# Last layer norm of a sandwich block: half of the statistics as activation sums, all of them in stages

**Profile.** One profiled execution on the slowest core, in us unless ns is written; L12 is line 12 of the kernel. 1 busy time (PEld: TensorE's weight loads), 2 busy tenths in 40 slices (PEclk: granted clock), 3 DMA queues, 4 the chain that ended last, 5 costly groups with the idle time before them and its releaser, 6 DMA issues. The chain is left out here.

```text
span 1456.7 us, 21291 instructions; the slowest of 8 cores (1427.2 to 1456.7 us)
## 1 busy us (share of the span) xinstructions
PE 1348.7 (93%) x7216; PEld 634.4 (44%) x7216; DVE 615.2 (42%) x1235; ACT 288.2 (20%) x423; POOL 238.6 (16%) x245
## 2 busy tenths in 40 slices
PE   3789999988899999999999999999999997999983
PEld 2334455533444444454444444444444443444431
DVE  5531277864322224422253535244244441253557
ACT  4544311120122121021101010111211111201122
POOL 5430012353000001000101010100010232032236
PEclk9889999999999999999999999999999998999997
DMA  7820344479422119411756567390295999476235
GB/s 207 256 77 1 55 168 155 166 154 243 85 80 72 65 66 192 69 65 65 165 110 149 112 115 146 75 207 23 72 173 89 174 210 215 134 156 116 88 116 188
DMA packets 46223, 184.80 MB, mean 127 GB/s; under 512 B 6208, under 2 KB 6208, under 8 KB 38592
## 3 DMA queue, kind: packets, MB, share of 16 engines
q0 software_dynamic: 18464, 103.05, 36.2%
q1 hardware_dynamic: 27680, 80.72, 16.4%
HBM read 203.61 MB, written 55.75 MB: 178 GB/s over the span
## 5 line engine op out<-in xcount | busy, mean ns | idle before, releaser
L329 PE MATMUL ob<-sall,SG 128*128 128x512 bf16 x1024 | 234.4, 386 | 14.9 <-DVE acc L890 6.8
L890 DVE TENSOR_TENSOR acc<-acc,ob 128x512 f32<-128x512 f32 x288 | 186.9, 687 | 7.6 <-PE ob L329 6.5
L329 PEld LDWEIGHTS ob<-sall,SG 128*128 128x128 bf16 x1024 | 101.0, 99 | 141.4 <-issue 25.4
L280 POOL DMA_DIRECT2D eall<-we x48 | 25.7, 557 | 765.5 <-PE h1pb L329 764.5
L329 PE MATMUL ob<-eall,GT 128*128 128x512 bf16 x592 | 135.3, 382 | 0.0
L850 DVE TENSOR_TENSOR SG<-sg,h2pb 128x512 bf16<-128x512 f32 x64 | 44.0, 688 | 199.5 <-PE h2pb L329 189.2
L329 PE MATMUL h1pb<-n2fm,sall 128*128 128x512 bf16 x512 | 122.7, 383 | 0.0
L329 PE MATMUL h1pa<-n2fm,sall 128*128 128x512 bf16 x512 | 120.9, 379 | 0.9 <-DVE SG L850 0.9
L329 PE MATMUL h2pb<-n2fm,sall 128*128 128x512 bf16 x512 | 121.1, 379 | 0.0
L329 PE MATMUL h2pa<-n2fm,sall 128*128 128x512 bf16 x512 | 120.9, 379 | 0.0
L329 PE MATMUL avp<-n1tm,pt 128*128 128x512 bf16 x512 | 118.9, 377 | 0.0
(11 more groups left out here) (137 smaller groups left out, 1410.7 us busy)
## 6 DMA issues: line engine op xcount, KB each, us to landing
eall<-we POOLq DMA_DIRECT2D x48, 1024.0 KB, 20.9
ys<-ysb SPq DMA_DIRECT2D x37, 512.0 KB, 2.7
xr<-x SPq DMA_DIRECT2D x32, 512.0 KB, 4.9
sall<-ws POOLq DMA_DIRECT2D x10, 1536.0 KB, 38.6
xst<-xs SPq DMA_DIRECT2D x39, 260.0 KB, 2.7
ys<-zrow SPq DMA_DIRECT2D x16, 512.0 KB, 10.3
x2s<-x2t SPq DMA_DIRECT2D x16, 512.0 KB, 2.9
x2r<-x2s SPq DMA_DIRECT2D x16, 512.0 KB, 4.3
```

Of the source, the lines that this page charges most:

```text
L280: E(eng, lambda e, o=out_ap, i=in_ap, ss=s: e.dma_start(out=o, in_=i).then_inc(ss, 16))
L329: return lambda e: e.matmul(out, lhsT, rhs, start=start, stop=stop, skip_group_check=True)
L890: bank_free[k] = put("vector", lambda e, a=a, k=k: e.tensor_add(a, a, ob[k][:]), "dve")
```

**Timings so far.**

| | before |
|---|---|
| measured, median of 3 | 1464.23 us (1463.53 to 1467.92) |
| profiled execution's own time | 1458.29 us |
| its span, slowest core | 1456.7 us (cores: 1427.2 to 1456.7) |
| PE busy over the span | 1348.7 us (93%) |
| VectorE / ScalarE / GpSimd busy over the span | 42% / 20% / 16% |
| 1432 to 1457 us: busy PE / VectorE / ScalarE / GpSimd | 5.35 / 17.60 / 7.35 / 14.87 us |
| 1432 to 1457 us: granted clock | 0.74 |

**Task.**

```python
def _layernorm(x, axis=-1, eps=1e-5):
    m = jnp.mean(x, axis=axis, keepdims=True)
    v = jnp.var(x, axis=axis, keepdims=True)
    return (x - m) / jnp.sqrt(v + eps)
...
# _L0_attn_ref: softmax((x*w_lhs) @ (x*w_rhs).T) @ x, per sequence
# _L0_ffn_ref: shared MLP (hidden 4096) plus 2 of 8 experts (hidden 1024)
shared = jax.nn.silu(xf @ shared_w1.T) * (xf @ shared_w2.T) @ shared_w3.T
...
x = x + _layernorm(_L0_attn_ref(_layernorm(x), w_lhs, w_rhs))
x = x + _layernorm(_L0_ffn_ref(_layernorm(x), ...))
```

**Patch.** Tiles 0 and 2 of every block get their statistics from two ScalarE activations that accumulate along the row: one sums `acc`, the other sums the squares of `acc` minus the mean; both write their elementwise result to the unused `ysb`. Tiles 1 and 3 (in the last block the third and fourth, and the first and second on ScalarE) keep the statistics on VectorE. For the first three blocks, five hooks per block replace four, with sums, squares, roots and outputs of different tiles in each; the last block gets four stages, one after each tile's accumulation, which also take the hooks still left. The negated mean moves from `final_out` to the statistics. The loop that emptied the hooks ahead of the last `p2` is gone.

```diff
--- before.py
+++ after.py
@@ -191,6 +191,7 @@
     bns = [sb_seq(f"bns{b}", [P, 12], F32) for b in range(2)]
 
     mv, vpe, rstd, nmr, bnst = mv2, ve2, r2, nm2, bns
+    sums, sqs = vey, d2y
     assert pp <= ARENA_B, f"persist overflow {pp}"
 
     class Ps:
@@ -855,6 +856,13 @@
         return tv
 
     rel_act = []
+
+    def then(*fs):
+        def f():
+            for g, a in fs:
+                g(*a)
+        return f
+
     add_tok = {}
     last_p1 = [None]
 
@@ -889,10 +897,16 @@
                 else:
                     bank_free[k] = put("vector", lambda e, a=a, k=k: e.tensor_add(a, a, ob[k][:]), "dve")
                 add_tok[(u, ti)] = bank_free[k]
-            if u == NSU - 1 and tb < 3:
-                hooks.append(lambda ti=ti: final_stats(ti))
-            elif u == NSU - 1:
-                final_stats(ti)
+            if u == NSU - 1 and tb == 3:
+                final_stage(tt)()
+        if u == NSU - 1 and tb < 3:
+
+            i = 4 * tb
+            hooks.extend([then((act_sum, (i,)), (dve_stats, (i + 1,))),
+                          then((act_square, (i,)), (act_sum, (i + 2,))),
+                          then((act_root, (i,)), (act_square, (i + 2,)), (final_out, (i + 1,))),
+                          then((dve_stats, (i + 3,)), (act_root, (i + 2,)), (final_out, (i,))),
+                          then((final_out, (i + 2,)), (final_out, (i + 3,)))])
         SG_free[b] = t
         return t
 
@@ -1151,12 +1165,6 @@
 
         loop("sync", sp_turn)
 
-    def then(*fs):
-        def f():
-            for g, a in fs:
-                g(*a)
-        return f
-
     def zeros():
 
         wt("gpsimd", state["tab"])
@@ -1215,22 +1223,50 @@
         yk_tok[i] = gather(i, 1)
 
 
-    def final_stats(i):
+    def root(i, t):
+        wt("gpsimd", t)
+        state[("rstd", i)] = put("gpsimd", lambda e: e.tensor_tensor(
+            rstd[:, i:i + 1], vpe[:, i:i + 1], mhalf[:], ALU.pow), "pool")
+
+    def dve_stats(i):
         b = i % 2
         a = acc[i]
         V(lambda e: e.drain(), False)
         V(lambda e: e.bn_stats(bnst[b][:, 0:6], a[:, 0:512]), False)
         V(lambda e: e.bn_stats(bnst[b][:, 6:12], a[:, 512:1024]))
         V(lambda e: e.bn_aggr(mv[:, 2 * i:2 * i + 2], bnst[b][:]))
+        V(lambda e: e.tensor_scalar(nmr[:, i:i + 1], mv[:, 2 * i:2 * i + 1], -1.0, None, ALU.mult), False)
+        root(i, put("vector", lambda e: e.tensor_scalar(
+            vpe[:, i:i + 1], mv[:, 2 * i + 1:2 * i + 2], float(EPS), None, ALU.add), "dve", drain=True))
+
+    def act_sum(i):
+
+        wt("scalar", add_tok[(NSU - 1, i)])
+        state[("sum", i)] = put("scalar", lambda e: e.activation(
+            ysb[:], acc[i][:], ACT.Identity, accum_out=sums[:, i:i + 1]), "act", drain=True)
+
+    def act_square(i):
+        wt("vector", state[("sum", i)])
         t = put("vector", lambda e: e.tensor_scalar(
-            vpe[:, i:i + 1], mv[:, 2 * i + 1:2 * i + 2], float(EPS), None, ALU.add), "dve")
-        wt("gpsimd", t)
-        state[("rstd", i)] = put("gpsimd", lambda e: e.tensor_tensor(
-            rstd[:, i:i + 1], vpe[:, i:i + 1], mhalf[:], ALU.pow), "pool")
-        if i > 0:
-            final_out(i - 1)
-        if i == NT - 1:
-            final_out(i)
+            nmr[:, i:i + 1], sums[:, i:i + 1], -1.0 / D, None, ALU.mult), "dve", drain=True)
+        wt("scalar", t)
+        state[("sq", i)] = put("scalar", lambda e: e.activation(
+            ysb[:], acc[i][:], ACT.Square, bias=nmr[:, i:i + 1], accum_out=sqs[:, i:i + 1]), "act", drain=True)
+
+    def act_root(i):
+        wt("vector", state[("sq", i)])
+        root(i, put("vector", lambda e: e.tensor_scalar(
+            vpe[:, i:i + 1], sqs[:, i:i + 1], 1.0 / D, float(EPS), ALU.mult, ALU.add), "dve"))
+
+    def final_stage(tt):
+
+        i = NT - 4
+        left = hooks.pop(0) if hooks else then()
+        return [then((act_sum, (i,)), (left, ())),
+                then((act_sum, (i + 1,)), (left, ()), (act_square, (i,))),
+                then((act_square, (i + 1,)), (dve_stats, (i + 2,)), (act_root, (i,))),
+                then((dve_stats, (i + 3,)), (act_root, (i + 1,)),
+                     *[(final_out, (k,)) for k in range(i, NT)])][tt]
 
     def x2_load(i):
         if i < NX2:
@@ -1242,7 +1278,6 @@
         b = i % 4
         wt("vector", state[("rstd", i)])
 
-        V(lambda e: e.tensor_scalar(nmr[:, i:i + 1], mv[:, 2 * i:2 * i + 1], -1.0, None, ALU.mult))
         t = put("vector", lambda e: e.scalar_tensor_tensor(
             nmr[:, i:i + 1], nmr[:, i:i + 1], rstd[:, i:i + 1], shift[:, i:i + 1], ALU.mult, ALU.add), "dve")
         wt("scalar", t)
@@ -1321,8 +1356,6 @@
         if u < NEXP:
             expert(u, pending)
             pending = None
-    while hooks:
-        hooks.pop(0)()
     pending()
 
     for i in range(NT - 4, NT):
```

**Estimate beforehand.** TensorE should bound the stage but loses time to other engines' fixed orders, with VectorE pacing the last block. Gains of 2 (last wait), 3 (earlier boundaries) and 2 to 3 us (last block) sum to about 7: 1457 us, between 1452 and 1462.5.

**Outcome.** Change in run time: -0.43%.

The changed kernel took 1458.79 us (median of 9 runs, 1456.14 to 1462.03), the kernel before 1464.79 us (median of 9 runs, 1460.38 to 1500.01). The ratio is 0.9957 with a 95% interval of 0.9939 to 0.9976: 6.3 us less, between 3.5 and 8.9. The ratio compares fast runs alone and leaves out the one slow run, of 1500.01 us.

The account below looks back on a forecast made before the run.

Parts of the forecast that it names:

- the first term: Start of the last block's ob products: TensorE's wait of 4.1 us falls to about 2, a gain of 2 us.
- the two others: Two earlier block boundaries: 3 us net gain; last block, first ob product to the end: 2 to 3 of 27 us.
- the ring at the last boundary: Last piece: a 1.24 us output activation precedes Silu, awaiting a scale made after the SG product; TensorE sits 4.09 us.
- 6.8 us of waits for accumulations: Four p2 starts or bank reuses wait for VectorE's accumulations; some 4 us go at the two earlier boundaries, 3 net.
- a piece's Silu would wait only for ScalarE's own work: With statistics and outputs pieces apart, each Silu waits for at most two ScalarE activations of 1.24 us.
- the 2 to 3 us in the last block: Half the statistics leave VectorE, but GpSimd gets five additions of 2.34 us with roots behind: 2 to 3 us gained.
- roots behind a backlog: Last block: roots of tiles 12 and 13 behind GpSimd's additions lengthen it 8 us, about 1467.5 us; slower by over 0.3%: 0.06.

**Why the prediction was right in its total and wrong in two of its parts.**

The time was forecast 7 us lower, at 1457 in a range of 1452 to 1462.5; it is 1458.79, and the ratio of 0.9957 (0.9939 to 0.9976) is a gain of 6.3 us. The forecast was a sum of three terms: 2 us at the start of the last block's ob products, 3 at the two boundaries before it, 2 to 3 inside the last block. The traces show 2.4, 1.7 and 0.1 to 0.3, about 4.3 in all. So the first term held, the two others were too large, and that the measured 6.3 came so near to 7 is luck as far as the traces tell. 4.3 us alone would be 0.29% of the time, just under the 0.3% that the forecast called faster.

**The main cause.** TensorE waits less for VectorE at the block boundaries ahead of the last block's products. (The ob products are those with w3, which VectorE adds to the accumulators; they can start only when the SG products, VectorE's products of a piece's Silu and h2, are made, and their second half only when VectorE has emptied the banks.) From the end of the first block's ob products to the last block's first one, TensorE took 4.1 us less on cores at like clock (72.3 to 68.2 us, and 74.0 to 69.8). Its waits there give the same: the start of the last block's ob products fell from 4.09 to 1.71 us, a bank reuse in the third block from 2.72 to 2.12, one in the second from 1.78 to 1.66, and a wait of 0.94 for an SG product is gone, 4.04 in all. In the last block, from its first ob product to the end of the span, the eight cores gained 0.1 to 0.3 us. So about 4.3 us of the measured 6.3 are seen in the two traces, and this lies within the interval of 3.5 to 8.9.

**Right: the ring at the last boundary.** The prediction said that an output activation stands ahead of the next Silu on ScalarE and waits for a scale that VectorE makes behind the SG product. Before, the last Silu started 4.40 us after the h1 products of its piece were issued; after, 1.99 us. The forecast for the wait of TensorE behind it was "about 2" from 4.1, and it measured 1.71.

**The first step that failed: at the two earlier boundaries.** The forecast read 6.8 us of waits for accumulations, put them down to the same ring and let some 4 of them go, 3 net. Of the 6.8, 2.3 lay inside the last block, where TensorE did not set the pace; their going was worth nothing. Of the 4.50 at the two earlier boundaries only 0.72 went (1.78 to 1.66 and 2.72 to 2.12). With the wait of 0.94 for an SG product, which had not been counted, the gain at like clock was 1.7. What failed is the step that a piece's Silu would wait only for ScalarE's own work. At these two boundaries the new order still puts an output activation ahead of the Silu, and its scale behind a tile's statistics on VectorE, which stand behind an SG product. The changed kernel at the third block's products:

```profile
1406.29 1.24 ACT L1285 ACTIVATE osb<-acc,nm,r 128x1024 f32<-128x1024 f32 x1 [3.74 <-DVE nm L1281]
1407.44 0.57 ACT L842 ACTIVATE sg<-h1pa 128x512 f32<-128x512 f32 x1
...
1408.18 0.69 DVE L851 TENSOR_TENSOR SG<-sg,h2pa 128x512 bf16<-128x512 f32 x1 [2.04 <-ACT sg L842]
1408.78 1.43 DVE L1281 SCALAR_TENSOR_TENSOR nm<-nm,r,shift 128x1 f32<-128x1 f32 x2
1410.14 3.06 DVE L898 TENSOR_TENSOR acc<-acc,ob 128x512 f32<-128x512 f32 x5
```

The SG product starts 3.8 us after the first ob product, where it was 5.8 before. But the scales of two outputs, 1.43 us, now stand between it and the accumulations, which before followed it at once; so the accumulations come only 0.6 us sooner, and that is the 0.60 that the wait fell. At the second block's products the SG product comes 1.47 us sooner, the two scales take 1.44, and the wait fell by 0.12.

**The clock made the boundaries look larger on the slowest core.** From the end of the first block's ob products to the last block's first one the slowest core, core 5 in both profiles, gained 5.89 us and not 4.1. The second half of the third block's ob products took it 6.16 us for 20 matmuls before and 4.48 after, which is 1.7 us of the 5.89. In the kernel before the granted clock was 0.50 from 1407.9 to 1409.9 us, the lower of the two levels (1.2 GHz), and 1.00 again from 1410.2; in the changed kernel it was 1.00 throughout. TensorE had stood idle 2.72 and 2.12 us just before these products. But the clock fell there on 5 of 8 cores before and on 4 of 8 after, so with these gaps it is nearly as likely in either kernel. What makes up the rest between the 4.3 us of the traces and the 6.3 measured, this or spread upstream, is not settled; the slowest core's own span lay between 1454.6 and 1460.5 us in the nine runs of the changed kernel. The Trainium skill, "TensorE: Matmul & The Clock Gate", section "What's actually happening", says that the gate passes pulses by how busy the array was recently; the cores agree in that the fall comes behind an idle gap, and show that a gap of 2.1 or 2.7 us can go either way.

**The second step that failed: the 2 to 3 us in the last block.** The forecast expected them from half of the statistics leaving VectorE, less the roots that queue behind GpSimd's additions. VectorE was busy 7.9 us less (22.56 to 14.65), and the last accumulation ended 13.3 us after the first ob product where it had been 19.2. All of it was given back behind that point: 11.0 us from the last accumulation to the end became 16.7. Three things are seen in the rows:

- The outputs of all four tiles are issued behind the last tile's statistics. Tile 12's residual addition starts 17.7 us after the block's first ob product (1445.20 less 1427.51); in the kernel before, it started 15.6 us after it (1442.17 less 1426.55), although its accumulation ended later there. Output work that used to be spread between accumulations is bunched at the end.
- Tiles 12, 13 and 14 are added on GpSimd, one behind the other, 7.94 us. At the forecast's 2.34 each they would be 7.0; the last one took 3.3.
- The store of tile 15 is issued behind that of tile 14, and tile 14 is now the last to be added (1453.14, the end of the span 4.4 us later). Before, tile 14 was added by 1452.42 and tile 15 by 1453.50, and the span ended 3.2 us later. So the final additions end 25.6 us after the first ob product against 27.0, and 1.2 of these 1.3 us are lost again behind them. There the last two stores are now issued one right behind the other, and the slowest store takes 3.5 to 3.6 us to land on the eight cores where it took 2.8 to 2.9.

The last of GpSimd's roots ended 3.2 us after the last accumulation. The forecast's worry, roots behind a backlog, is in the chain of waits (the additions of tiles 10 and 11 run until 1441.83, four roots follow), but VectorE's own statistics of the last tile end at 1442.75 and its first output scale follows at 1443.37, so it cost at most some tenths.

**What is not settled.** The change did two things in the first three blocks: it moved statistics to ScalarE and it staged all of them. VectorE was busy 39.3 of 73.8 us in that stretch before and 32.7 of 68.1 after, so it was not full in either. That, and the ring of SG product, statistics, scale, output and Silu, speak for the order and against the load, but this is argued from two traces and not shown by a run that has only one of the two. It may even be that the order with all statistics on VectorE would wait less at the last p1, since what the Silu still stands behind are a square and a sum on ScalarE; this too is untested. That moving the two scales behind the accumulations would free the 1.4 us at each of the two earlier boundaries, and that sharing the last additions would shorten the end, is not measured either.

**What to carry to other kernels.**

Where one piece's output stands in an in-order queue ahead of the next piece's first step, make sure that it doesn't wait for something that comes out of the same piece; put each dependent step one piece later, and look at every boundary for what the new order puts ahead of the step that frees the banks. When a last block without products behind it is sped up on one engine, look at what drains after it: outputs bunched behind the last statistic cost here as much as the faster accumulations had gained. And compare executions by the stretch that was changed, from a point that both share, on all cores: the spans of the two profiles had the wrong sign.

**What the runs showed of the hardware that was not expected.**

**Additions on VectorE and GpSimd took turns.** A residual addition on VectorE (two f32 inputs in SBUF, 128x1024) and one on GpSimd did not overlap. In the changed kernel GpSimd's second addition ends at 1449.85. VectorE's addition, which had started at 1448.56, ends 1.09 us after that, at 1450.94. On core 0 VectorE's addition started later against GpSimd's (1434.07) and took 1.76 instead of 2.38, and again it ended at 1435.83, 5.73 us after the start of GpSimd's row, as on core 5 (5.74). GpSimd's third addition, begun at that handover, took 3.3 us instead of 2.34. The additions of the changed kernel from 1445 us on, by tile (durations in ns, minimum, median and maximum):

```profile
L1290 POOL TENSOR_TENSOR osb<-osb,x2r x3: 2339/2351/3315, 1445.2 to 1449.8; 128x1024 f32<-128x1024 f32 x3
L1290 DVE TENSOR_TENSOR osb<-osb,x2r x1: 2377/2377/2377, 1448.6 to 1448.6; 128x1024 f32<-128x1024 f32 x1
```

The kernel before agrees: GpSimd's last addition ends at 1452.42 and VectorE's, started at 1451.18, ends 1.08 us later, at 1453.50. So VectorE's addition needs 1.1 us and the rest of its 2.3 was waiting, and moving one addition from GpSimd to VectorE can be estimated from these rows to save 2.34 less 1.09, or 1.25 us, not 2.34.

**Even a scale of one column was held.** The scale of an output (SCALAR_TENSOR_TENSOR of 128x1, both tensor inputs in SBUF) takes VectorE 0.22 us. Beside an addition on GpSimd it lasted until that addition ended. The kernel before:

```profile
1430.30 2.34 POOL L1255 TENSOR_TENSOR osb<-osb,x2r 128x1024 f32<-128x1024 f32 x1 [1.31 <-ACT osb L1250]
...
1430.77 1.88 DVE L1246 SCALAR_TENSOR_TENSOR nm<-nm,r,shift 128x1 f32<-128x1 f32 x1
```

In that kernel five scales of the last block were issued beside such an addition on each of the eight cores, and all 40 ended 0.00 to 0.03 us behind the addition's end. The accumulations stand behind these scales in VectorE's queue, so this was part of what spaced them. In the changed kernel it is the 1.43 us of the two scales above: the first of them was issued at 1408.78, the second didn't start before 1410.01, as GpSimd's addition came to its end (1410.07).

The Trainium skill, "VectorE: DVE Perf Modes", section "Two Vector instructions with no wait between them", says of the second SBUF read interface that VectorE uses for the second of two SBUF inputs that it is shared with GpSimd. By that the two additions would hinder each other, and the trace agrees with the 1.09 us, the 3.3 and the 40 scales above. Instructions with one input in SBUF were not held: two additions with the other input in PSUM (acc with ob) took 1.28 us beside a GpSimd addition (from 1434.85 us on), as against 1.27 in the kernel before with next to none beside them, and the statistics of 128x512 took 0.69 and 0.68 us either way.
